# Softmax attention: the maxima units of a step behind its first and third score instead of its second and fourth

## The edit

In each step the first unit is issued after score 0 (was: after score 1) and the second after score 2 (was: after score 3). Nothing is added or removed. Before, the order of a step was s0 s1 U0 s2 s3 U1 W; after, it is s0 U0 s1 s2 U1 s3 W, where W is the weighted sum. The transposition of step 8 keeps its place between the last of these and W.

```diff
                     done.then_inc(s_ready, 1)
-                    if j % 2 == 1 and not (last and g + ahead >= NG):
+                    if j % 2 == 0 and not (last and g + ahead >= NG):
                         unit(b, g + ahead, us[j // 2])
                 if k == 9 - 1 and not (last and g == NG - 1):
                     transpose_maxima(b, g, last)
```

## The computation

```python
scores = jnp.einsum('bqhd,bkhd->bhqk', qq, kk) * scale
causal = jnp.tril(jnp.ones((S, S), dtype=bool))
scores = jnp.where(causal[None, None], scores, jnp.finfo(scores.dtype).min)
probs = jax.nn.softmax(scores, axis=-1)
y = jnp.einsum('bhqk,bkhd->bqhd', probs, v).reshape(B, S, H)
```

## Where the time went without the edit

| What | us |
|---|---|
| time, median of 3 (lowest, highest) | 1732.12 (1727.81, 1732.67) |
| profiled execution: its own time | 1728.8 |
| profiled execution: its span | 1727.1 |
| softmax stage, 754 to 1274 us of the span | 520 |
| busy in that stage: TensorE | 487.61 |
| busy in that stage: ScalarE | 343.13 |
| busy in that stage: VectorE | 324.71 |
| TensorE idle in the stage before a score, until a DMA of the maxima lands | 35.0 |

### Profiler output for the unedited kernel

One profiled execution on the slowest core, in us unless ns is written; L12 is line 12 of the kernel. 1 busy time (PEld: TensorE's weight loads), 2 busy tenths in 40 slices (PEclk: granted clock), 3 DMA queues, 4 the chain that ended last, 5 costly groups with the idle time before them and its releaser, 6 DMA issues. The chain is left out here.

```text
span 1727.1 us, 25910 instructions
## 1 busy us (share of the span) xinstructions
PE 1485.7 (86%) x8921; PEld 991.4 (57%) x8921; DVE 1013.7 (59%) x1799; ACT 744.6 (43%) x1770; POOL 323.3 (19%) x399
## 2 busy tenths in 40 slices
PE   6999999999987477579999999985968858999993
PEld 5677777777776243234444444442336747888882
DVE  6536446446433388656767777763415555657776
ACT  3512412412410333036776666753744423555643
POOL 3100100100100344000000000000006547404336
PEclk9999999999998789569999999997989869999997
DMA  4000100100100375552443534472035503535424
GB/s 137 25 25 1 49 24 0 49 24 0 49 1 23 85 259 185 125 170 63 95 91 70 102 78 88 95 247 63 18 118 176 167 22 124 170 105 161 146 91 139
DMA packets 119462, 157.95 MB, mean 91 GB/s; under 512 B 14348, under 2 KB 92556, under 8 KB 116284
## 3 DMA queue, kind: packets, MB, share of 16 engines
q1 hardware_dynamic: 113212, 139.77, 28.0%
q0 software_dynamic: 6144, 16.79, 3.1%
HBM read 89.97 MB, written 66.06 MB: 90 GB/s over the span
## 5 line engine op out<-in xcount | busy, mean ns | idle before, releaser
L1050 DVE TENSOR_REDUCE sm_mx<-sm_psMax 128x2 f32<-128x1024 f32 (+3 forms) x384 | 353.6, 954 | 180.5 <-PE sm_psMax L1140 90.3
L1103 ACT ACTIVATE pt<-sm_psS 128x512 f32<-128x512 f32 (+3 forms) x768 | 327.6, 494 | 192.2 <-PE sm_psS L1195 151.8
L1192 PE MATMUL sm_psS<-sm_qs,sm_ks 99*128 99x512 bf16 (+3 forms) x768 | 213.0, 333 | 38.4 <-DMA sm_qs<-sm_mt 35.0
L1137 PE MATMUL sm_psMax<-sm_ks,sm_qs 96*128 96x512 bf16 (+3 forms) x768 | 217.3, 346 | 26.2 <-DMA sm_vp<-v_rows 20.6
L1192 PEld LDWEIGHTS sm_psS<-sm_qs,sm_ks 99*128 99x128 bf16 x768 | 69.2, 98 | 207.1 <-ACT pt L1103 128.1
L1178 PE MATMUL sm_psO<-pt,sm_vp 128*32 128x512 f32 (+3 forms) x1536 | 163.4, 498 | 0.4 <-ACT sm_yb L1089 0.4
L1137 PEld LDWEIGHTS sm_psMax<-sm_ks,sm_qs 96*128 96x128 bf16 x768 | 73.1, 101 | 85.7 <-issue 26.5
L515 PE MATMUL psX<-kx,qf 128*128 128x256 f32 x512 | 116.1, 389 | 0.0
L463 PE MATMUL psX<-xs,kf 128*128 128x257 f32 x512 | 115.9, 380 | 0.0
L515 PEld LDWEIGHTS psX<-kx,qf 128*128 128x128 f32 x512 | 100.1, 196 | 15.0
L1140 PE MATMUL sm_psMax<-sm_mask,sm_ident 128*128 128x128 bf16 x512 | 107.9, 229 | 0.0
(11 more groups left out here) (254 smaller groups left out, 2827.5 us busy)
## 6 DMA issues: line engine op xcount, KB each, us to landing
x_slots<-sm_clear SPq DMA_DIRECT2D x2, 4864.0 KB, 23.9
ex_xg<-x_slots SPq DMA_DIRECT2D x76, 128.0 KB, 2.1
y_slots<-ex_y_rows SPq DMA_DIRECT2D x76, 128.0 KB, 1.7
v_rows<-lp_vs SPq DMA_DIRECT2D x4, 2048.0 KB, 10.7
sm_vp<-v_rows SPq DMA_DIRECT2D x16, 512.0 KB
y_cols<-sm_yb SPq DMA_DIRECT2D x32, 256.0 KB, 3.7
rt_yT<-y_cols SPq DMA_DIRECT2D x8, 1024.0 KB, 7.3
k_parts<-lp_part SPq DMA_DIRECT2D x24, 256.0 KB, 2.4
```

The source lines that it names most:

```text
L1050: dve.tensor_reduce(mx[par][:, part, i, 2 * jj:2 * jj + 2], psA[u % 2][:, :, 0:w], AX.X, ALU.max).then_inc(max_used, 1)
L1103: nc.scalar.activation(pt[:, k % 3, j, 0:n], psB[(k * GH + j) % 3][:, 0:n], ACT.Exp).then_inc(e_ready, 1)
L1137: last = pe.matmul(psA[u % 2][:, a, 0:w], q[0:QK_ROWS, j, i * P:(i + 1) * P], kk[0:QK_ROWS, j, part * HALF:part * HALF + w], start=True, s ...
L1192: done = pe.matmul(psB[(k * GH + j) % 3][:, 0:n], ks[g][:, j, i * P:(i + 1) * P], qs[g][:, j, q0:q0 + n], start=True, stop=not diagonal)
```

## Forecast, written ahead of the run

TensorE was taken to bound the softmax stage, busy 487.61 of 520 us. The transposition's 4.1 us and some tenths from ScalarE made 4.5 us off: 1732.1 - 4.5 = 1727.6 us, range 1721 to 1733.

## Measured

Run time stayed within half a per cent, down by 0.48%.

The kernel after the change takes 1722.33 us (median of 8 runs, 1720.41 to 1725.77) where the kernel before takes 1732.94 us (8 runs, 1727.81 to 1735.42). The ratio is 0.9952, with a 95% interval of 0.994 to 0.9965: faster by 0.48%, some 8.3 us, by the interval 6.1 to 10.4. The two medians lie further apart, by 10.6 us, since these 8 runs of the kernel before lie rather high: 24 runs of it taken beside the first three experiments have a median of 1730.85 us. The time lies in the predicted range, near its lower end; the gain is 8.3 us where 4.5 us were forecast.

A forecast was written before the change was run, and what follows sets the result against it.

The forecast's parts named there:

- The transposition's wait: Step 8: transposition waits 0.27 us for VectorE's reduction of the first unit; removed in 15 groups, 4.1 us gained.
- ScalarE: the step that failed: Before scores, TensorE idles for ScalarE only 1.3 us in all; more even spacing gains some tenths of a us.
- VectorE's turn: Softmax stage: units keep their distance to each other, so VectorE's turn for a unit's buffer changes little; no us given.
- the prediction's bad case: Unit behind first score meets unreduced buffer: 0.05 us in 174 steps, 8.7 us, about 1737 us; slower by over 0.3%: 0.10.

The follow-up runs named there:

- the first three experiments: Against the kernel before (1730.85 us): only the first unit moved, 1725.34 us; only the second unit moved, 1734.33 us; old order with a shorter exponential in steps 6 and 7, 1726.43 us.

## Looking back

### Why the prediction was half right

**The main cause.** The change took two small waits off a TensorE that is otherwise full. A matmul's loss is counted here from start to start, less the time that the columns of the one before it need. One wait is that of the maxima's transposition for VectorE in step 8: 4.25 us lost before, 0.37 after. The other, in steps 6 and 7, is that of each fourth score for ScalarE's exponential of the first, whose PSUM bank it reuses: 5.32 us lost before, 1.69 after. With the units at the new places in these three of the twelve steps only, the kernel takes 1722.32 us against 1730.93 us, ratio 0.9952, the same ratio as the full change. With the new places in the nine other steps only, it takes 1729.97 us, ratio 0.9997 with an interval of 0.9986 to 1.0007: nothing that can be told from noise, though its trace has each group 0.10 us shorter, where the full change has 0.65.

**The transposition's wait: right in place, and in size by two small errors that cancel.** The prediction said that the transposition waits 0.27 us in each of 15 groups for the reduction of that step's first unit, and that one score's advance of this unit would remove 4.1 us. The traces show 3.9 us gone: there are 14 such waits, since in the fifteenth group no unit stands in that step and nothing was lost, and each loses 0.30 us before and 0.03 after. No run left this wait out of the code. That it is VectorE's is read from the rows: the transposition's weight load starts 0.11 to 0.12 us behind the end of that reduction in the kernel before, in the kernel after and in all five others, whether TensorE had stood waiting or not. GpSimd, which makes the transposition's input, was done over 5 us ahead of it. Its worth is the rest of a sum: a group takes 31.12 us before, 30.83 with the scores' wait alone taken away (by a shorter exponential) and 30.57 with the new places in steps 6, 7 and 8 only, so about 0.26 us a group belong to the transposition. With only the first unit moved the transposition's loss is also 0.38 us, and the kernel takes 1725.34 us against 1730.85 us; not all of that is the transposition's, as the second units' waits for VectorE fell there as well, from 3.38 to 0.45 us.

**ScalarE: the step that failed.** The prediction said that a more even spacing of the scores has hardly anything to give, since TensorE stands idle for ScalarE before a score for only 1.3 us in all. From that it took some tenths of a us for this term. The term was mis-sized: the delay of the fourth scores was 5.32 us in steps 6 and 7 and 1.49 us in step 11, and 4.5 us of it went. With the order of before and half of the first score's exponential left out in steps 6 and 7, the kernel takes 1726.43 us against 1730.85 us (ratio 0.9972, interval 0.9959 to 0.9984), and that delay falls to 0.83 us: the wait was real and cost 4 to 5 us. The forecast gain of 4.5 us was therefore about half of the 8.3 us measured. That the time still lay in the predicted range, 1721 to 1733 us, is luck as far as ScalarE goes: no term of the prediction would have brought it to 1722 us.

Why the list of waits hid it can be read from the rows. The prediction took the list's row for the matmuls. The score's wait ends at its weight load, a row of its own, and the same list for the weight loads of the kernel before, in the softmax stage, reads:

```profile
PEld sm_psS L1192 <- ACT pt L1103: 128.1, 214, 0.8
```

This sum is no size either, as weight loads run beside matmuls that keep TensorE busy: in one step 6 the weight load of the fourth score had 0.36 us of idle time before it, while the score came 0.19 us late. The matmuls' row errs the other way. A score of 512 columns is drawn 0.38 us long, but the next matmul can start 0.22 us after its start. In that step 6 the fourth score started 0.41 us after the third (896.84 to 897.25): 0.19 us were lost, of which only 0.03 us lie beyond the drawn 0.38 us and can count as idle. The Trainium skill (TensorE: Matmul & The Clock Gate, section "Step-by-step: what each phase is for") states that back-to-back matmuls follow each other by their columns, since the drain of one overlaps the fill of the next; the traces agree, with two scores of 512 columns 0.60 us long together. The Trainium skill (Perfetto Trace Analysis, section "Tensor Engine Instruction (MATMUL, LD_WEIGHTS)") says that a matmul's end in a profile is estimated and not observed; the rows fit this, as two scores of which the second was late (0.79 us together) differ from two in a row (0.60 us) only by the start of the second.

**Why steps 6 and 7.** In the step 6 that was looked at, from the first score's start, the bank is busy for 1.03 us (896.16 to the end of the exponential at 896.16 + 0.43 + 0.60 = 897.19), and the fourth score came 0.06 us later. From that start to the fourth score's turn TensorE has three scores of 0.22 us, the first itself among them, and one unit. Step 6's unit has 128 columns and its mask product, twice over, 4 x 0.06 = 0.24 us: 0.90 us in all, 0.2 us short. Step 7's has 256 columns, so about 0.1 us is missing. In most other steps, with wider units or masked scores, the fourth score lost little (at most 0.6 us a step over one execution). Step 11, whose scores have 128 columns and whose units are as narrow as step 6's, lost 1.49 us before and 0.60 after; no run tested its cause by itself. With the second unit also ahead of the fourth score the work covers the wait in steps 6 and 7: in the groups that have units there the fourth score is no longer late.

**VectorE's turn: right for this change, by both units moving together.** The prediction said that the units keep their distance to each other, and named as the way to a slower kernel that a unit meets its buffer still being reduced. In the change the second units' waits went from 3.38 to 2.75 us and the first units' from 0.06 to 0.87 us, where the prediction's bad case had 8.7 us for the first units. That danger is real all the same: with only the second unit moved a score ahead, its buffer came free no sooner, since VectorE reduces the unmoved first unit before it; the second units waited 10.84 us, and the kernel took 1734.33 us against 1730.85 us (ratio 1.0021, interval 1.001 to 1.0033), although its fourth scores had lost their wait.

### What to carry to other kernels

In a full TensorE stream, measure waits by the distance of starts against the columns between them, since idle time that is counted from drawn lengths misses a part of every delay: here up to 0.16 us each time, the 0.38 us that a score of 512 columns is drawn less the 0.22 us that it costs. With a rotation of PSUM banks, add up the matmul work between two uses of a bank in the step where it is shortest, and compare it with matmul, eviction and signal together. Moves that are harmless as a pair need not be harmless singly: look at what each does to the spacing of the consumer's work.

### What was not expected

Moving the second unit alone cost 3.6 us, though it took more off the scores (5.32 to 1.68 us in steps 6 and 7, 1.49 to 0.60 us in step 11) than it added in any single step: the new wait for VectorE was spread over four steps of each group (1, 3, 5 and 11), 0.08 to 0.17 us at a time, and came to 7.5 us in all.
